# The same instructions of a two-layer network in another planned order

**Trace summary.** The page is one execution under the profiler, slowest core; times in us unless marked ns, Lnnn a source line. Parts: engine busy times, 40 slices in busy tenths (PEclk is TensorE's granted clock), DMA queues, the critical chain, the costliest instruction groups (busy, mean ns, idle before and its releaser), DMA issues.

```text
span 1493.1 us, 16947 instructions
## 1 busy us (share of the span) xinstructions
PE 1353.1 (91%) x5780; PEld 1099.1 (74%) x5780; DVE 1086.0 (73%) x1687; ACT 814.0 (55%) x1403; POOL 449.2 (30%) x406
## 2 busy tenths in 40 slices
PE   1489999799997999989999899979999799998999
PEld 0367887688876887768877688768787688777887
DVE  7877887687786886867967678758787587763443
ACT  2456556455565655655555655656556465564532
POOL 5344202441034411433024520244203351122100
PEclk9799999999999999999999999999999899998999
DMA  6386666876768657776568766687575865766543
GB/s 129 82 212 168 201 175 177 204 177 184 191 163 203 170 185 189 213 159 173 192 154 234 177 174 188 161 214 175 181 192 166 200 174 179 183 190 149 135 160 103
DMA packets 192678, 262.56 MB, mean 176 GB/s; under 512 B 20432, under 2 KB 94160, under 8 KB 192592
## 3 DMA queue, kind: packets, MB, share of 16 engines
q1 hardware_dynamic: 174928, 211.15, 46.2%
q0 software_dynamic: 17664, 50.34, 19.5%
HBM read 194.19 MB, written 67.24 MB: 175 GB/s over the span
## 4 chain that ended last, share of the span: by engine, by line
PE 38%; DMA 30%; DVE 15%; ACT 6%; issue 5%; POOL 4%; SPq 1%; DVEq 0%; POOLq 0%; ACTq 0%
DMA R<-in_w_dram 18%; PE po L387 7%; PE po L388 7%; PE po L389 7%; PE ph L370 6%; PE ph L374 6%; PE ph L372 6%; DVE W2s L355 5%; DMA xr<-in_x_dram 4%; DMA W2s<-in_w_dram 3%; DMA EB<-ep_scratch 3%; ACT R L301 2%; DVE yl L260 2%; DVE gl L405 2%; DMA td_scratch<-Ts 2%
## 5 line engine op out<-in xcount | busy, mean ns | idle before, releaser
L370 PE MATMUL ph<-yh,W1h 128*128 128x512 f32 x896 | 363.5, 406 | 109.3 <-ACT UVs L423 77.0
L387 PE MATMUL po<-W2h,gh 128*128 128x512 f32 x1024 | 402.6, 393 | 0.0
L388 PE MATMUL po<-W2l,gh 128*128 128x512 f32 x1024 | 401.4, 392 | 0.0
L389 PE MATMUL po<-W2h,gl 128*128 128x512 f32 x1024 | 400.6, 391 | 0.0
L372 PE MATMUL ph<-yl,W1h 128*128 128x512 f32 x896 | 356.4, 398 | 0.0
L374 PE MATMUL ph<-yh,W1l 128*128 128x512 f32 x896 | 356.2, 398 | 0.0
L400 ACT ACTIVATE ph<-ph,b1t 128x512 f32<-128x512 f32 x256 | 168.4, 658 | 258.9 <-PE ph L374 110.6
L370 PEld LDWEIGHTS ph<-yh,W1h 128*128 128x128 f32 x896 | 172.1, 192 | 166.7 <-ACT UVs L423 91.7
L405 DVE TENSOR_TENSOR gl<-ph,gh 128x512 fp32r<-128x512 f32 x256 | 175.8, 687 | 161.5 <-ACT gh L403 160.2
L355 DVE SCALAR_TENSOR_TENSOR W2s<-EB,SC,W2s 128x128 f32<-128x128 f32 x512 | 225.5, 492 | 37.8 <-DMA W2s<-in_w_dram 28.0
L387 PEld LDWEIGHTS po<-W2h,gh 128*128 128x128 f32 x1024 | 195.0, 190 | 41.5
(11 more groups left out here) (73 smaller groups left out, 1327.8 us busy)
## 6 DMA issues: line engine op xcount, KB each, us to landing
R<-in_w_dram POOLq DMA_DIRECT2D x64, 512.0 KB, 7.8
W2s<-in_w_dram SPq DMA_DIRECT2D x128, 256.0 KB, 5.6
uv_scratch<-UVs SPq DMA_DIRECT2D x128, 256.0 KB, 2.4
UVs<-uv_scratch SPq DMA_DIRECT2D x128, 256.0 KB, 3.3
X<-in_xT_dram SPq DMA_DIRECT2D x58, 390.0 KB, 6.2
td_scratch<-Ts SPq DMA_DIRECT2D x64, 256.0 KB, 2.4
xr<-in_x_dram SPq DMA_DIRECT2D x16, 1024.0 KB, 9.0
xr<-in_b_dram POOLq DMA_DIRECT2D x16, 1024.0 KB, 11.4
```

What stands on the lines that cost most here:

```text
L370: e.matmul(bank[:, :], W1h[:, f, blk, wc], yh[:, s, c, :], start=first and c == 0, stop=False, skip_group_check=not first)
L387: e.matmul(po[t][:, :], gh[:, late, st], W2h[:, k, :], start=first, stop=False)
L388: e.matmul(po[t][:, :], gh[:, late, st], W2l[:, k, :], start=False, stop=False)
L389: mm = e.matmul(po[t][:, :], gl[:, late, st], W2h[:, k, :], start=False, stop=last)
```

**Timings so far.**

- median of 3 runs: 1498.4 us
- the profiled execution, its own time: 1494.92 us
- its span: 1493.1 us
- TensorE matmuls (PE) busy: 1353.1 us, 91%
- VectorE (DVE) busy: 1086.0 us, 73%
- ScalarE (ACT) busy: 814.0 us, 55%
- GpSimd (POOL) busy: 449.2 us, 30%
- mean granted TensorE clock: 0.971

**Task.**

```python
y = zX * lap_x(x) + zY * lap_y(x) + zR * x * (1 - x)     # (8, 1024, 512)
lt = y[:, 1:17]                                          # 16 tokens of each sequence
even, odd = lt[:, ::2], lt[:, 1::2]
m1 = (even[:, :4, :, None] * odd[:, :4, None, :]).reshape(8, 2048, 512)
m2 = (even[:, 4:, :, None] * odd[:, 4:, None, :]).reshape(8, 512, 2048)
h = einsum('bsd,hd->bsh', y, W1) + scale * einsum('bsd,bhd->bsh', y, m1) + b1
h = gelu(h)
out = x + einsum('bsh,oh->bso', h, W2) + scale * einsum('bsh,boh->bso', h, m2) + b2
```

**Modification.** The instructions, their operands and sizes are the same. Only planned times move, together with the few marks and staging slots that go with them. In a sequence b > 0, `w1_pair` plans the load of EB1, the outer product and the adding DMA of a period 38 to 40 units earlier than before (10 to 38 for periods 1 and 2). The `w2_tile` times go from 100 + 38 n to 180 + 35 n after the start of the second half before it. The stencil of the next sequence starts earlier and runs in steps of 51 units instead of 54. The first two operand parts come 68 and 70 units earlier. The DMA that adds b2 to xr comes 37 units later. `half1` loads its two staged tiles in other slots of UVs, and the first of the two layer 2 groups is put down as four entries of one token tile each.

```diff
--- before.py
+++ after.py
@@ -222,7 +222,7 @@
             y_ = y12[h][:, :, 128 * q:128 * q + 128]
             four = lambda a: a.rearrange("p (c s) -> p c s", c=4)
             if b:
-                T = t0(b - 1, 0, 0) + 54 * (n + 1)
+                T = t0(b - 1, 0, 0) + 30 + 51 * n
                 s, pair = 0, SS
                 w = [T + a for a in (-4, 19, 29, 37, 43, 47, 51)]
                 free_y = [addS.at(b - 1, "S4"), opd.at(b - 1, 1), opd.at(b - 1, 4)] if h == 0 \
@@ -262,7 +262,7 @@
 
         def operands(b):
             T = t0(b - 1, 1, 0)
-            w = [T + a for a in (38, 74, 56, 84, 90, 110, 116, 146, 152)] if b else \
+            w = [T + a for a in (-30, 4, 56, 76, 82, 104, 110, 140, 146)] if b else \
                 [us(a) for a in (22, 25, 34, 35.2, 36, 36.4, 37.5, 37.6, 39.5)]
             lo, hi = ytile.at(b, 3), ytile.at(b, 7)
             parts(b, w[0], 0, A11, p1.at(b - 1, 7), lo)
@@ -286,7 +286,9 @@
 
         def w1_pair(b, i):
             T, f, j = t0(b, 0, i), i % 2, i // 2
-            w = [T + a for a in (-134, -90, -80, -50, -43, -39, -30, -45, -39, -29.5, -24)] if b or i else \
+            ahead = (-134, -90, -80) if b == 0 and i == 1 else (-134, -110, -100) if i == 1 else \
+                (-150, -122, -112) if i == 2 else (-172, -130, -118)
+            w = [T + a for a in (*ahead, -50, -43, -39, -30, -45, -39, -29.5, -24)] if b or i else \
                 [us(a) for a in (14, 18, 20, 25, 26.5, 27.5, 29, 24.6, 25.5, 28.2, 29)]
             back = outer.at(b, i - 1) if i else outer.at(b - 1, 7)
             k = d_e1.dma(sp, w[0], [(EB1[:, :], EP[8 * b + j:8 * b + j + 1,
@@ -336,7 +338,7 @@
 
 
         def w2_when(b, n):
-            return t0(b - 1, 1, 0) + 100 + 38 * n if b else 54 * (n // 2) + (6 if n % 2 == 0 else 34)
+            return t0(b - 1, 1, 0) + 180 + 35 * n if b else 54 * (n // 2) + (6 if n % 2 == 0 else 34)
 
         k_e2 = {}
 
@@ -414,14 +416,14 @@
             fy = [loE.at(b, 0, i - 2)] if i > 1 else [loL.at(b - 1, 1, 6 + i), loE.at(b - 1, 1, 4 + i)]
             m = p1[b, i] = product(T, X, f, 0, yh0, yl0, 0, True, loB.at(b, i), opd.at(b, 0), *fx)
             cpP[b, i] = act.put(T + 6, lambda e: e.activation(UVs[:, 0, :], X[:, :], ACT.Copy), m,
-                                c11.at(b, i - 1) if i else c21.at(b - 1, 6),
+                                c11.at(b, i - 1) if i else c22.at(b - 1, 6),
                                 ytile.at(0, 7) if b == 0 else None)
             m = p2[b, i] = product(T + 6, Y, f, 2, yh0, yl0, 1, True, loB.at(b, i), opd.at(b, 1), *fy)
             c11[b, i] = dve.put(T + 12, lambda e: e.tensor_tensor(Y[:, :], Y[:, :], UVs[:, 0, :], ALU.add),
                                 m, cpP.at(b, i))
             m = p6[b, i] = product(T + 15, X, f, 4, yh0, yl0, 3, False, loT.at(b, i), opd.at(b, 3), cpP.at(b, i))
             cpU[b, i] = act.put(T + 21, lambda e: e.activation(UVs[:, 1, :], X[:, :], ACT.Copy), m,
-                                stU.at(b, i - 1) if i else c22.at(b - 1, 6),
+                                stU.at(b, i - 1) if i else c21.at(b - 1, 6),
                                 ytile.at(0, 7) if b == 0 else None)
             stU[b, i] = d_us[0].dma(sp, T + 24, [(UV[i, 0], UVs[:, 1, :])], cpU.at(b, i), ldU.at(b - 1, i))
             m = p5[b, i] = product(T + 30, X, f, 3, yh0, yl0, 2, False, loT.at(b, i), opd.at(b, 2), cpU.at(b, i))
@@ -434,31 +436,30 @@
             gelu(b, 0, i, 1, X, (T + 54, T + 57, T + 60), p3.at(b, i))
 
         def half1(b, i):
-            T, s = t0(b, 1, i), 2 * (i % 2)
+            T = t0(b, 1, i)
+            su, sv = ((1, 0), (2, 3))[i % 2]
             Z, Q = ph[i % 4], ph[(i + 2) % 4]
             f, o = blk1(i)
-            free = [[c11.at(b, 7), stU.at(b, 7)], [stV.at(b, 7), c22.at(b - 1, 7)]][i] if i < 2 else [c21.at(b, i - 2)]
-            ldU[b, i] = d_uv[s].dma(sp, T - (28 if i else 12), [(UVs[:, s, :], UV[i, 0])], stU.at(b, i), *free)
-            ldV[b, i] = d_uv[s + 1].dma(sp, T - (27 if i else 11), [(UVs[:, s + 1, :], UV[i, 1])], stV.at(b, i), *free)
+            free = c21.at(b, i - 2) if i > 1 else (stU.at(b, 7), stV.at(b, 7))[i]
+            ldU[b, i] = d_uv[su].dma(sp, T - (26 if i else 14), [(UVs[:, su, :], UV[i, 0])], stU.at(b, i), free)
+            free = c22.at(b, i - 2) if i > 1 else (c11.at(b, 7), c22.at(b - 1, 7))[i]
+            ldV[b, i] = d_uv[sv].dma(sp, T - 30, [(UVs[:, sv, :], UV[i, 1])], stV.at(b, i), free)
             fz = [loE.at(b, 0, i + 4), loL.at(b, 0, i + 6)] if i < 2 else [loE.at(b, 0, i + 4), loE.at(b, 1, i - 2)] if i < 4 \
                 else [loL.at(b, 1, i - 4), loE.at(b, 1, i - 2)]
             m = p7[b, i] = product(T, Z, f, o, yh1, yl1, 0, True, loQ.at(b, i), opd.at(b, 5), *fz)
-            c22[b, i] = dve.put(T + 6, lambda e: e.tensor_tensor(Q[:, :], Z[:, :], UVs[:, s + 1, :], ALU.add),
+            c22[b, i] = dve.put(T + 6, lambda e: e.tensor_tensor(Q[:, :], Z[:, :], UVs[:, sv, :], ALU.add),
                                 m, ldV.at(b, i), loE.at(b, 0, i + 6) if i < 2 else loL.at(b, 1, i - 2))
             m = p4[b, i] = product(T + 18, Z, f, o + 1, yh1, yl1, 1, False, loQ.at(b, i), opd.at(b, 6), c22.at(b, i))
-            c21[b, i] = dve.put(T + 24, lambda e: e.tensor_tensor(Z[:, :], Z[:, :], UVs[:, s, :], ALU.add),
+            c21[b, i] = dve.put(T + 24, lambda e: e.tensor_tensor(Z[:, :], Z[:, :], UVs[:, su, :], ALU.add),
                                 m, ldU.at(b, i))
             gelu(b, 1, i, 0, Q, (T + 9, T + 18, T + 20.7), c22.at(b, i))
             gelu(b, 1, i, 1, Z, (T + 27, T + 36, T + 39), c21.at(b, i))
 
         def l2_of(b, h, i, T, h_next):
-            if h_next == 0:
-                m = layer2(T + 12, b, h, i, 0, [0])
-                l2E[b, h, i] = layer2(T + 21, b, h, i, 0, [1, 2, 3])
-                w = T + 36
-            else:
-                l2E[b, h, i] = layer2(T + 6, b, h, i, 0, [0, 1, 2, 3])
-                w = T + 24
+            spots = (12, 21, 24, 27) if h_next == 0 else (6, 9, 12, 15)
+            for t in range(4):
+                l2E[b, h, i] = layer2(T + spots[t], b, h, i, 0, [t])
+            w = T + (36 if h_next == 0 else 24)
             if i < NI - 1:
                 l2L[b, h, i] = layer2(w, b, h, i, 1, [0, 1, 2, 3])
             else:
@@ -477,7 +478,7 @@
                          k_ep, *[stO.at(bb, hh, t) for t in range(4)],
                          addS.at(b, "S2") if h == 0 else addS.at(b + 1, "S2"),
                          opd.at(b, 2) if h == 0 else opd.at(b + 1, 2))
-            ldX[b, h] = d_xa.dma(pool, when + 25, [(xr[:, :, :], bass.AP(b2.tensor, 0, [[0, 128], [0, 4], [1, D]]))],
+            ldX[b, h] = d_xa.dma(pool, when + 62, [(xr[:, :, :], bass.AP(b2.tensor, 0, [[0, 128], [0, 4], [1, D]]))],
                                  k, accum_op=ALU.add)
 
 
```

**Forecast.** The prediction took TensorE to bound the kernel, busy 1353.1 of 1493.1 us. Of 77 us of waits about 55 would go, 1498.4 - 55 giving 1443 us, range 1412 to 1487.

**Outcome.** Change in run time: -3.4%.

The kernel after takes 1445.1 us (median of 4 runs, 1442.67 to 1447.04) against 1497.54 us before. The ratio is 0.9657, with a 95% interval of 0.9625 to 0.9689: 3.4% faster. The profiled execution has a span of 1440.9 us, 52.2 us less than before.

What follows compares the result with a forecast made beforehand.

Steps and rivals of the forecast that it cites:

- What blocks TensorE: First token half, fourth product: TensorE waits 77.0 us for ScalarE's UVs copy, stuck behind the weight DMA; about 55 go.
- The lead itself: Layer 1 weight DMA into R1: issued at T-118 instead of T-80, leaving 68 units, 15 us, to the copy at T-50.
- What comes back: Scaled copies into R1, right behind VectorE's W1l subtraction: ScalarE waits there whenever VectorE lags, returning some of the gain.
- the bad case that it priced: ScalarE's new wait on VectorE: 1.5 us in each of 64 periods, 96 us against 77, 1515 us; slower had chance 0.08.
- the other moves as nearly free: Moves besides the lead: no instruction added; W2 tiles give VectorE about one tile more per sequence in the first half.
- move little: W2 tiles: five began in the second half, now four; VectorE gets about one more (4 x 0.5 + 0.7 us) per sequence.
- The b2 addition: GpSimd DMA adding b2 to xr: goes 8 us later, behind the next weight load, which it had delayed.

**Why the prediction was right, and where it missed.**

**The main cause.** ScalarE works in order, and 48 times in the 64 periods of the first token half it stood in front of a copy whose data a DMA had not yet delivered, while TensorE waited for a small copy of a PSUM bank further back in the same order. Beginning the layer 1 weight update up to 40 units (9 us) earlier removed this. That edit alone took the kernel from 1496.1 to 1467.8 us, ScalarE's wait for that DMA from 108.9 to 5.8 us and TensorE's wait for the bank copy from 77.0 to 9.9 us; with the whole change these are 1445.1, 5.5 and 28.4 us. The change without that edit took 1529.9 us, slower than before. With the loads left alone and only ScalarE's copy of the weights planned 14 units later, its DMA wait still fell to 34.7 us and the kernel took 1482.3 us, without a new wait of TensorE for the weights, though with 34.4 us at the next bank copy: it was the copy's place in ScalarE's order. The Trainium skill, page "PSUM — Partial Sum Buffer", section "Engine vs sequencer instructions", calls the queues of ScalarE, VectorE and GpSimd strict FIFO; the traces agree: after 8.11 us of waiting at one copy, ScalarE ran the next four instructions without a pause, and the last matmul that the fourth of them needed had started 8.5 us before it.

**What blocks TensorE, and how large the gain is.** The prediction read TensorE's 77.0 us as ScalarE's queue blocked by the weight DMA, and took 55 us of it as the gain, 1443 us in all. The mechanism is right, and the measured time is 1445.1 us. But that the number came so close is in good part luck. TensorE's waits fell by 40.5 us and its busy time by 12.1 us. The second part was not in the sum: in the kernel before, each of the six waits of 6.0 to 7.1 us had been followed by at least seven matmuls at the lower clock, 0.43 us apart instead of 0.23. A term left out made up for waits that fell less than the 55 us said. And the edit that was to bring all of it brought 28 us; the rest came with moves that had no term in the sum.

**The lead itself.** The prediction counted 68 units, 15 us, from the earlier DMA to ScalarE's copy at T-50, 50 units ahead of the period. T-50 is GpSimd's first read of the same data; ScalarE's copy is planned at T-45, so it has 73 units, 16.5 us. That is more than the longest landing before, 14.3 us, so the conclusion holds.

**What comes back.** It said that the outer product, now right behind VectorE's last read of the buffer, would make ScalarE wait for VectorE. It does, 45.8 us in 30 waits, 0.7 us for each of the 64 periods, where the bad case that it priced had 1.5 us in each and the kernel at 1515 us. It cost far less than feared.

**The step that failed: the other moves as nearly free.** The prediction said that the W2 tiles (the layer 2 weights) "move little", did not price the moves of stencil and operands at all, and put the whole gain on the lead. That was wrong in size. In planned time the W2 tiles move by 80 units for the first and 35 for the last, 18 to 8 us later. The lead alone is worth 28 us of the 52. The change without its W2 times took 1465.8 us, so these are worth 20.7 us, but only with the other moves in place: on top of the lead alone they brought 5 us, which the intervals do not resolve. With the lead alone, 52.1 us of TensorE's waits (8.1 us before) stood at the first bank copy of a period, behind W2 copies of ScalarE that waited up to 5.9 us for VectorE. Once the DMA no longer blocked ScalarE, VectorE's lag did. And without the lead the same moves cost 34 us. The parts of the plan do not add up; each is worth something only against the bottleneck that the others leave. Which of the moves other than the W2 times is needed stays open.

**The b2 addition.** The prediction counted it a help that the DMA adding b2 comes 8 us later and no longer stands in front of a weight load. In the kernel before it did stand there: the eight weight loads right behind it landed after 13.1 to 14.3 us, and the TensorE waits that followed sum to 48.5 of the 77.0 us. But the lead takes these waits away by itself, and with the lead in place the later addition is no help: put back, the kernel took 1434.4 us, 10.7 us less than the whole change, though weight loads again took up to 13.5 us. GpSimd's waits for xr (93.8 us in that run, 62.2 us with the whole change) did not decide the time: the run with more of them was the faster one. What the later b2 addition alone would have done to the kernel before was not run.

**What to carry to other kernels.**

When the fullest engine waits for a tiny instruction of an engine that is half idle, look at what stands in front of that instruction: the cure is to make its data come earlier or to place it later, and the second test tells the two apart. Judge a plan's parts together, since undoing one (here 85 us for the lead, against 28 us when added alone) does not give what it brings by itself. Put a moved DMA back by itself before keeping it: here the later addition of b2 cost 0.8%. And when a few waits are much longer than the rest, look at what they share: here one load of each sequence, issued right behind a larger one, stood behind 48.5 of the 77.0 us.

**What the runs showed of the hardware.**

VectorE and GpSimd hold each other up. In the kernel before with only the weight loads begun earlier, a VectorE subtraction over 128x1024 (L260), of which the median is 1.22 us, took 2.61 us when it started at 243.27 us, just after GpSimd's subtraction that reads R (243.19 us, for 1.59 us): 243.19 + 1.59 = 244.78, and 1.22 us later it is 246.0, about where it ended (245.88). GpSimd's next instruction, 0.73 us at its shortest, took 1.61 us in turn. This kernel line of VectorE over all its runs (minimum, median, maximum ns):

```profile
L260 DVE TENSOR_TENSOR yl<-y,yh x48: 1211/1220/2615, 37.4 to 1304.1; 128x1024 fp32r<-128x1024 f32 x48
```

The Trainium skill, page "SBUF — State Buffer", section "Who interferes with whom", has the rule: a VectorE instruction with two SBUF inputs and a GpSimd instruction that reads SBUF block each other fully, the one that comes second waiting for the first. These lines agree. It also makes a plan's order change the work itself: VectorE, with the same 1687 instructions, was busy 1133.8 us with those loads alone begun earlier, 1086.0 us before, 1067.9 us after and 1056.7 us with the b2 addition put back. That these differences are all such overlaps is argued, not shown.

A 512 KB load that GpSimd issues right behind its 1024 KB one lands late. Issued 0.8 to 1.6 us behind the b2 addition, the eight weight loads of the kernel before took 13.1 to 14.3 us, against a median of 7.8 us for all 64. In the kernel after, where the next load comes 6.8 us or more behind that addition, no weight load took more than 9.2 us. Whether the order in the queue or the shared transfer rate does it, these runs do not show.

TensorE's clock is part of the price of a wait: the same 5780 matmuls were busy 1336.5 us in the fastest kernel and 1373.6 us in the slowest.
